# Small tiles for block 0 of the scores, whole exps, the second residual ahead of the lookups, and coefficients in quarters

## What was changed

The far keys and the 64 keys of block 0 are multiplied in tiles of 32 keys, four to a group of 32 rows, into partitions 32 i to 32 i + 31 of block 0's columns; k_far, its fill on ACT, its copies and the pad's memset on POOL go away. The two exps of set 3 stand together ahead of `o_copy(2)`. On PE, `times_v(3)`, `outputs(2)` and `outputs(3)` move up among the first groups of `hidden`, `transpose_o(1)` stands ahead of the last group of `hidden(0, 1)`, coefficients of batch 0 come in four quarters, and `coefficients(1)` stands later in `up_project(0)`. On DVE, `att_normalise(2)` moves behind `top_best`, `top_places(0)` behind `ffn_stats(1)`, and `ffn_norm(1)` ahead of `first_hots(0)`.

```diff
@@ pool @@
-            pool.memset(k_rep[:, :, :, 0:KB], 0.0).then_inc(k_pad_set, 1)
...
-            pool.wait_ge(k_far_set, 1)
-            for b in range(B):
-                pool.wait_ge(k_ready, NC * (b + 1))
-                for i, n in enumerate(FAR):
-                    pool.tensor_copy(k_far[:, b, :, i, QB * i:QB * i + QB], k_rep[:, b, :, FAR[n]:FAR[n] + QB]).then_inc(k_far_set, 1)
@@ scalar @@
-            nc.scalar.copy(k_far[:, :, :, :, :].rearrange("p b c i k -> p (b c i k)"), zero.broadcast_to([128, B * NC * 256])).then_inc(k_far_set, 1)
...
-            exps(3, (0,))
+            exps(3)
             o_copy(2)
-            exps(3, (1,))
             act.wait_ge(half_set, 1)
             nc.scalar.activation(silu_table[:, :], half_neg[:, :], ACT.Silu)
             o_copy(3)
@@ vector @@
+            ranks_of = top_best(*pairs)
             att_normalise(2)
-            ranks_of = top_best(*pairs)
             att_normalise(3)
             names = top_names(0, *ranks_of)
-            top_places(0, *names)
             att_residual(1)
             ffn_stats(1)
+            top_places(0, *names)
+            ffn_norm(1)
             first_hots(0)
-            ffn_norm(1)
             one_hots(0)
@@ tensor, scores @@
-                           start=(n == 0), stop=False)
+                           start=False, stop=False)
+                def first():
+                    for g, r in enumerate(rows):
+                        for i, (n, at) in enumerate(((2, FAR[2]), (3, FAR[3]), (0, KB), (0, KB + QB))):
+                            mm(score_ps[s][QB * i:QB * i + QB, g, 0:128], k_rep[r, b, c, at:at + QB], q_own[r, b, c, n].rearrange("p j q -> p (j q)"),
+                               start=True, stop=False)
...
-                    if s == 0:
-                        pe.wait_ge(k_pad_set, 1)
-                    if c == 0:
-                        pe.wait_ge(k_far_set, 2 * b + 3)
                     pe.wait_ge(max_ready, s + 1)
-                    near(0)
+                    first()
                     near(2)
-                    for i, n in enumerate(FAR):
-                        for g, r in enumerate(rows):
-                            mm(score_ps[s][:, g, 0:128], k_far[r, b, c, i, :], q_own[r, b, c, n].rearrange("p j q -> p (j q)"), start=False, stop=False)
@@ tensor, coefficients @@
-            def coefficients(b, halves=range(2)):
+            def coefficients(b, half, quarters=range(2)):
...
-                    for gi in range(NG // 2):
+                for gi in range(NG // 4 * quarters[0], NG // 4 * (quarters[-1] + 1)):
@@ tensor, order @@
             times_v(2)
-            hidden(0, 0, (0, 1))
+            hidden(0, 0, (0,))
+            times_v(3)
             outputs(2)
+            hidden(0, 0, (1,))
+            outputs(3)
             hidden(0, 0, (2, 3))
-            times_v(3)
-            hidden(0, 1, (0,))
-            outputs(3)
-            hidden(0, 1, (1, 2, 3))
-            hidden(0, 2, (0, 1))
+            hidden(0, 1, (0, 1, 2))
             transpose_o(1)
-            hidden(0, 2, (2,))
+            hidden(0, 1, (3,))
             project_o(1)
-            hidden(0, 2, (3,))
+            hidden(0, 2)
             hidden(0, 3)
             transpose_xn2(1)
             query(1)
             hidden(1, 0, (0,))
             sub_keys(1)
             hidden(1, 0, (1, 2, 3))
-            coefficients(0, (0,))
-            hidden(1, 1)
-            coefficients(0, (1,))
-            hidden(1, 2)
+            coefficients(0, 0, (0,))
+            hidden(1, 1, (0, 1))
+            coefficients(0, 0, (1,))
+            hidden(1, 1, (2, 3))
+            coefficients(0, 1, (0,))
+            hidden(1, 2, (0, 1))
+            coefficients(0, 1, (1,))
+            hidden(1, 2, (2, 3))
             hidden(1, 3)
-            up_project(0, range(11))
-            coefficients(1, (0,))
-            up_project(0, range(11, 14))
-            coefficients(1, (1,))
-            up_project(0, range(14, 16))
+            up_project(0, range(13))
+            coefficients(1, 0)
+            up_project(0, range(13, 15))
+            coefficients(1, 1)
+            up_project(0, range(15, 16))
             up_project(1)
```

More of the change, by code:

```diff
@@ L135, in program @@
         k_rep = sb("k_rep", [128, B, NC, KALL])
-        k_far = sb("k_far", [128, B, NC, 2, 128])
         v_near = sb("v_near", [128, B, NBLK, NKV, VW])
@@ L218, in program @@
         v_set = sem("v_set")
-        k_pad_set = sem("k_pad_set")
-        k_far_set = sem("k_far_set")
         cols_set = sem("cols_set")
@@ L408, in silus @@
                                          ACT.Silu).then_inc(hs_ready, 1)
-            zero = nc.const_aps.tensor(0.0, [128, 1], F32)
-            nc.scalar.copy(k_far[:, :, :, :, :].rearrange("p b c i k -> p (b c i k)"), zero.broadcast_to([128, B * NC * 256])).then_inc(k_far_set, 1)
             xn_copy(0)
@@ L950, in hidden @@
                     last.then_inc(h_filled, 1)
-            def coefficients(b, halves=range(2)):
-                if b == 0 and 0 in halves:
-                    pe.wait_ge(sims_ready, 2 * B)
-                for half in halves:
+            def coefficients(b, half, quarters=range(2)):
+                if 0 in quarters:
+                    if b == 0 and half == 0:
+                        pe.wait_ge(sims_ready, 2 * B)
                     pe.wait_ge(hots_ready, 2 * b + half + 1)
@@ L959, in coefficients @@
                         pe.wait_ge(act_ready, 2)
-                    for gi in range(NG // 2):
[L961 to L966, removed]
+                for gi in range(NG // 4 * quarters[0], NG // 4 * (quarters[-1] + 1)):
+                    gg = NG // 2 * half + gi
+                    for part in range(3):
+                        for pair in range(2):
+                            r = slice(2 * NPICK * pair, 2 * NPICK * pair + 2 * NPICK)
+                            last = mm(coef_ps[:, 2 * half + pair, 2 * NI1 * gi:2 * NI1 * gi + 2 * NI1], hot2[b][r, gg // 2, :, gg % 2],
+                                      w_hot1[b][r, part, gg // 2, :, gg % 2], start=(gi == 0 and part == 0), stop=(part == 2))
+                if 1 in quarters:
                     last.then_inc(coef_filled, 1)
```

## The program it belongs to

```python
x = x + tanh(g_xattn) * attention(layernorm(x), ctx) @ Wo   # 32 heads of width 8, 8 kv heads,
        # keys: 128 of ctx in a window of 64, 128 of x in a window of 32, causal, ALiBi, softmax
xn = layernorm(x)
q = (xn @ Wq).reshape(b, t, 4, 2, 64)                       # product keys: 2 x 128 sub-keys a head
s1, i1 = top_k(q1 . keys1, 8);  s2, i2 = top_k(q2 . keys2, 8)
final, pick = top_k(s1[:, None] + s2[None, :], 8)           # 8 of 64 pairs in each of 4 heads
expert = i1 * 128 + i2                                      # clamped to the 2048 experts
x = x + tanh(g_ffn) * sum(silu(xn . e_down[expert]) * relu(final) * e_up[expert])
```

## Where the time went without the edit

| what | value |
|---|---|
| time, median of 3 runs | 96.93 us (96.73 to 98.81) |
| the profiled execution | 97.05 us, span 95.3 us (core 7) |
| PE (TensorE matmul) busy | 85.6 us, 90% |
| DVE (VectorE) busy | 59.6 us, 63% |
| ACT (ScalarE) busy | 27.7 us, 29% |
| POOL (GpSimd) busy | 6.9 us, 7% |
| granted TensorE clock | 1.000 on core 7, 0.997 to 1.000 on all |

### One profiled run, no edit

The page is one execution under the profiler, slowest core; times in us unless marked ns, Lnnn a source line. Parts: engine busy times, 40 slices in busy tenths (PEclk is TensorE's granted clock), DMA queues, the critical chain, the costliest instruction groups (busy, mean ns, idle before and its releaser), DMA issues.

```text
span 95.3 us, 3503 instructions; the slowest of 8 cores (93.6 to 95.3 us)
## 1 busy us (share of the span) xinstructions
PE 85.6 (90%) x1564; PEld 72.3 (76%) x1564; DVE 59.6 (63%) x209; ACT 27.7 (29%) x51; POOL 6.9 (7%) x20
## 2 busy tenths in 40 slices
PE   6974999979399999898999989699999998999980
PEld 2324898969399787697998879499999986888860
DVE  4363045937506764476969595996999999962010
ACT  6200210340834407525386352434221300000000
POOL 7160310110000000200000000200000000000000
DMA  0989451443223223233334223442100000001001
GB/s 21 236 203 325 180 121 30 110 117 109 78 80 95 92 91 94 75 93 105 117 110 105 52 70 110 110 106 77 45 0 10 0 0 0 7 7 55 0 0 55
DMA packets 5950, 7.84 MB, mean 82 GB/s; under 512 B 432, under 2 KB 4912, under 8 KB 5936
## 3 DMA queue, kind: packets, MB, share of 16 engines
q1 hardware_dynamic: 5936, 7.63, 28.3%
HBM read 7.36 MB, written 0.26 MB: 80 GB/s over the span
## 4 chain that ended last, share of the span: by engine, by line
PE 39%; DVE 23%; issue 22%; DMA 7%; ACT 3%; POOLq 1%; POOL 1%; SPq 0%
PE b_ps L714 21%; PE b_ps L978 10%; DMA first_sb<-first 7%; DVE m_neg L498 3%; DVE top_i L560 2%; PE b_ps L915 2%; DVE top_s L551 2%; DVE hs L647 1%; DVE m_neg L497 1%; DVE hs L642 1%; PE b_ps L929 1%; DVE probs L629 1%; PE b_ps L900 1%; DVE probs L282 1%; PE b_ps L885 1%
## 5 line engine op out<-in xcount | busy, mean ns | idle before, releaser
L947 PE MATMUL b_ps<-xn_t,down_sb 128*128 128x128 f32 x128 | 16.4, 279 | 0.0
L947 PEld LDWEIGHTS b_ps<-xn_t,down_sb 128*128 128x128 f32 x128 | 15.1, 192 | 0.6 <-issue 0.4
L978 PE MATMUL b_ps<-up_sb,hs 128*128 128x256 f32 x64 | 14.6, 383 | 0.0
L978 PEld LDWEIGHTS b_ps<-up_sb,hs 128*128 128x128 f32 x64 | 11.8, 190 | 1.8 <-issue 0.3
L374 ACT ACTIVATE probs<-b_ps 128x1024 f32<-128x1024 f32 x8 | 7.9, 1023 | 10.6 <-PE b_ps L714 10.6
L407 ACT ACTIVATE hs<-b_ps 128x512 f32<-128x512 f32 x8 | 4.8, 598 | 11.5 <-PE b_ps L947 11.5
L496 DVE TENSOR_REDUCE m_neg<-b_ps 128x4 f32<-128x256 f32 x4 | 1.7, 426 | 8.5 <-PE b_ps L714 8.5
L714 PEld LDWEIGHTS b_ps<-k_rep,q_own 32*128 32x128 f32 x192 | 6.1, 186 | 0.7 <-issue 0.2
L776 PE MATMUL b_ps<-const-bfloat16-1.0 128*128 128x512 bf16 x16 | 5.9, 546 | 0.8 <-PEq L1147 0.8
L714 PE MATMUL b_ps<-q_own,k_rep 32*128 32x128 f32 x128 | 5.5, 285 | 0.6 <-DVE m_rows L509 0.6
L714 PE MATMUL b_ps<-k_rep,q_own 32*128 32x128 f32 (+2 forms) x192 | 6.0, 265 | 0.0
(11 more groups left out here) (109 smaller groups left out, 140.1 us busy)
## 6 DMA issues: line engine op xcount, KB each, us to landing
down_sb<-down_t SPq DMA_DIRECT2D x8, 256.0 KB, 2.6
up_sb<-up SPq DMA_DIRECT2D x8, 256.0 KB, 2.7
first_sb<-first SPq DMA_DIRECT2D x1, 710.0 KB, 7.1
cb<-c_bf SPq DMA_DIRECT2D x1, 640.0 KB, 7.0
fwq_sb<-fwq SPq DMA_DIRECT2D x2, 256.0 KB, 2.6
second_sb<-second SPq DMA_DIRECT2D x1, 385.0 KB, 5.6
x_all<-x SPq DMA_DIRECT2D x1, 256.0 KB, 3.0
wo_sb<-wo SPq DMA_DIRECT2D x1, 256.0 KB, 7.2
```

The costliest lines, as they stand in the source:

```text
L947: last = nc.tensor.matmul(h_ps[c][:, i * T:(i + 1) * T], down_sb[:, k, a * NK:(a + 1) * NK], xn2_t[b][:, k, :], start=(k == 0), stop=(k == ...
L978: last = nc.tensor.matmul(up_ps[b][:, 0:HID], hs[b][:, a, :], up_sb[:, a, :], start=(a == 0), stop=(a == NI1 - 1))
```

## Measured

The edit cost 1.6% of the run time.

The changed kernel takes 98.52 us (median of 10 runs, 98.04 to 99.41), the kernel before 97.12 us beside it (10 runs, 96.58 to 98.81): ratio 1.016, 95% interval 1.0119 to 1.0202, so 1.2 to 2.0% slower. The profiled execution took 98.43 us with a span of 96.6 us on core 7.

What follows compares the result with a forecast made beforehand. PE was taken to bound the kernel, hardly resting from 25 us on. Terms -0.45 + 0.95 + 0.25 + 0.15 + 0.3 - 0.8 = +0.4 us gave 97.3 us, with 95.9 to 98.4 holding it 8 times in 10.

Steps and rivals of the forecast that it cites:

- All its work stays: From 25 us to the end PE hardly rests, so time moves only by work taken from PE and gaps between its calls.
- In set 0 the saving only lengthens the gap of 1.11 us: Before the turn of the maxima, which ends on DVE: set 0's saving of about 0.15 us gains nothing.
- Tiles, -0.45 us: Block 0's products: 32 small-tile records take 0.45 to 0.55 us instead of 0.67, saving about 0.15 in each of three sets.
- The silu, +0.95: Ahead of project_o(1): PE waits for a silu and the copies of o_t, about 1.35 us where 0.40 stood.
- Gaps at times_v(3) and outputs(3), +0.25: Gaps of about 0.25 us open at these calls, which now closely follow the exps and the table load.
- The copy of xn2 behind a silu, +0.15: Where the copy of xn2 comes behind a silu, PE's gap adds 0.15 us.
- The activations at the end, +0.3: At the end, only one group of up_project(0) covers the activations, adding 0.3 us.
- The two closed waits, -0.8: Waits of 0.47 us for xn and 0.31 for the last one-hots close, as more PE work stands ahead of them.
- The quarters move no work: Batch 0's coefficients in four quarters: no PE work is moved, so nothing is added to the sum.
- only one that ended faster: Sixteen tiles run side by side, a set saves 0.4 us (-1.2 in all), silu's gap partly absorbed: about 96.2 us.

## Looking back

### Why the prediction missed

The prediction was 97.3 us (95.9 to 98.4), 0.4 us more than before. The direction was right, the time above the range.

**The main cause.** Two things made the kernel slower, and the prediction had only the first, near its size (0.85 us). First, the new orders put 0.95 us on a core: from the turn of set 1's maxima to the end, core 4 takes 70.80 us in the changed kernel and 69.84 us with the tiles alone, both at full clock. Two parts were shown by undoing them: the quarters cost 0.59 us, and the silu ahead of the copies of o_t 0.62 us net. The tiles give back 0.5 us, so a core at full clock takes 0.44 us more than in the kernel before (70.36 us), as forecast. Second, the tiles take work away ahead of TensorE's wait for set 1's maxima, the rest there grows from 1.11 to 1.20 us, and behind it TensorE's clock falls to half for some 3.4 us on about half of the cores (46 of 96 records, two to six of the eight in an execution). Such a core takes 1.6 us more. With the tiles taken out again the clock fell on none of 32, with the tiles alone on 13 of 32. In all twelve recorded executions the slowest core was one of them, in one of them level with a core at full clock.

In times: undoing the orders gives 97.36 us, 1.2 less than the 98.52 of the whole change; keeping the clock up with one more round of products gives 97.86, 0.7 less and inside the range; undoing the tiles gives 98.55, no gain. So the orders are the larger part of the loss against before, and the fall of the clock is the part that the prediction lacked. The 97.86 still lie 0.6 above the 97.3 forecast: there six of the eight cores have a wait of 0.41 to 0.96 us of a kind whose cause is open (below).

**Step by step.**
- "All its work stays, so the time moves by what the change takes from PE's work and by the gaps it opens or closes between PE's calls." This premise failed: it took the clock as constant, without saying so. In the kernel before, with a rest of 1.11 us, it was. A rest of 1.32 us, made by one small VectorE copy and nothing else, brought the fall and took the kernel before from 97.0 to 98.43 us.
- "In set 0 the saving only lengthens the gap of 1.11 us", counted as zero. This is the step that put the time above the range: the gap became 1.20 us, 1.4 to 1.9 us behind its end the clock fell on four of the eight profiled cores, and each such core took 1.6 us more. With 0.22 us of products put in ahead of the gap, it was 0.89 us and the clock fell on none of 48 core records. The Trainium skill (TensorE: Matmul & The Clock Gate, What's actually happening) tells of a gate whose setting follows how busy TensorE has lately been, and of two levels; the traces agree on the levels, 0.50 and 1.00.
- Tiles, -0.45 us from 0.15 in each of three sets: measured 0.5 us on a core at full clock (70.36 to 69.84). The sum is right, by luck: a set saves 0.22 us, and only two of the three count. In set 2 TensorE waits 0.24 us for VectorE's o_norm instead, and the way to set 3's maxima stays at 11.95 us.
- The silu, +0.95 for a wait of 1.35 where 0.40 stood: 1.33 us measured. Right.
- Gaps at times_v(3) and outputs(3), +0.25: no wait came there. Core 7 ran on without a gap from 45.44 to 55.5 us. Wrong by the whole 0.25.
- The copy of xn2 behind a silu, +0.15: 0.65 against 0.46, so +0.19. The activations at the end, +0.3: 0.32. The two closed waits, -0.8: 0.47 for xn, and 0.31 to 0.37 for the one-hots, were gone. All right.
- "The quarters move no work", counted as zero: they cost 0.59 us, as with halves in their place the way from the query of batch 1 to the first coefficients of batch 1 fell from 19.61 to 19.02 us. The prediction had looked for idle time only, and this cost is none. This is the second step that failed, and the largest term missing from the sum for a core at full clock. The Trainium skill (TensorEngine Tiling (Array Packing), Key Properties) says that a change of tiling mode drains the engine; the coefficients are tiles of 64 rows and the experts' products of 128, and the measured 0.15 us a change fits that. The two kinds differ in type too, and no run here tells the two apart.
- Among rivals, the prediction named only one that ended faster. The slower side, where both misses lay, had no rival, and a chance of 0.11 beyond 2%.

The waits that changed with the orders sum to 0.93 - 0.47 + 0.19 - 0.36 + 0.32 = 0.61 us, the quarters add 0.59, together 1.20 where 0.95 was measured between the two kernels with tiles. The other 0.25 us is not accounted for. It lies ahead of the query of batch 1: from the turn of set 3's maxima to there core 4 takes 17.31 us with the tiles alone and 17.63 in the changed kernel, 0.32 more where the waits give 0.93 - 0.47 + 0.19 = 0.65. So that the sum of +0.4 fits the cores at full clock is in part luck: the 0.59 us of the quarters that it left out stand against the 0.25 that never opened and what was gained unseen here.

What stays open: the "issue" waits of 0.2 to 1.0 us, in which TensorE waits for nothing that the profile shows, behind long runs of small products. They stand near 29 us on some full-clock cores of the changed kernel and on most of the kernel with the added round; with the tiles alone no core has one. They stand in the last coefficients where k_far stays (0.16 to 0.71 us on all eight cores with the orders alone, at most 0.31 there in before). With the orders alone, core 4 has 0.43 us of it, and 70.36 + 0.95 + 0.43 = 71.7 is near its 71.8 us, so they go far to explain why that kernel was no faster than the changed one. What makes them was not tried. It also stays open why the clock falls behind this rest and not behind the one of 1.33 us ahead of the projection of batch 1 (at 55 to 57 us), where all eight cores keep it full.

### What to carry to other kernels

Before work is taken away from TensorE in front of a wait, look at how long it already rests there: time saved into a wait is not always free, since it can cost the clock for the next microseconds, and of the eight cores here the slowest was nearly always one that had it. Then look at the granted clock of every core behind the rest, in several executions, since not every rest of that length does it. A few products more ahead of the rest, overwritten afterwards, can be cheaper than none (98.52 to 97.86 us). Count the changes between kinds of matmul when work is interleaved finer, and check for each moved call what stands ahead of its input in the other engines' lists.

### What the runs showed of the hardware

- The granted clock fell from 1.00 to 0.50 some 0.8 to 2.2 us after the end of a rest of 1.2 to 1.3 us, with TensorE fully busy when it fell, and stayed there for some 3.4 us; with a rest of 1.11 us at the same place it never did (0 of 152 core records). Between never and about half of the cores lay 0.1 us of rest, together with the 0.2 us of work that the tiles took away ahead of it; 0.2 us of rest alone brought it on 25 of 80.
- Such a rest does not always do it: behind one of 1.33 us, some 31 us later in the changed kernel, all eight cores kept 1.00.
- Which cores have it changes from execution to execution: 46 of 96 in the changed kernel, two to six of the eight in an execution. Here it cost 1.6 us on a core, close to half of the 3.4 us.
- Sixteen tiles of 32x32 (32 records with 128 columns, float32) replaced twelve products of 32x128 (24 records) and took 0.22 us less.
- Four more changes between float32 products over 128 rows and bfloat16 ones over 64 cost 0.59 us, about 0.15 us each, that shows as busy.
